# A transformer block with routed experts: rows of a token scattered by expert as they are finished, not gathered by a computed list

### Which function is being tuned?

```python
for i in range(H):                       # _L0_attn_ref
    att = jnp.einsum('btd,bsd->bts', q_rot, k_rot) * scale
    if cascade_bias is not None:
        att = att + cascade_w[i - 1] * cascade_bias
    att = jax.nn.softmax(jnp.where(causal, -jnp.inf, att), axis=-1)
    head_outputs.append(jnp.einsum('bts,bsd->btd', att, v[:, i]))
    cascade_bias = jnp.mean(att, axis=1, keepdims=True)
out = jnp.concatenate(head_outputs, axis=-1) @ Wproj
...
logits = x @ gate_w.T                    # _L0_ffn_ref, 16384 tokens
sel, rw = jnp.argmax(logits, -1), jax.nn.sigmoid(jnp.max(logits, -1))
for e in range(8):
    xs = x * (rw * (sel == e))[:, None]
    out = out + (xs @ w_up[e].T) * jax.nn.silu(xs @ w_gate[e].T) @ w_down[e].T
...
x = _layernorm(x + attention(x))
x = _layernorm(x + experts(x))
```

### What does the change do?

The row buffer in DRAM now has 8 regions, one for each expert, of 4096 + 128 rows. A finisher works out each token's place in its expert's region: a running count per expert (`base`) plus the token's rank in the quad, found by five products with a triangular and an all-ones matrix (`f_place`, `f_sum`). Four indirect DMAs of GpSimd per quad scatter the rows there (`f_send`), where one plain store of SyncE stood. Rows carry one more element, the token's number, which comes in with x and later gives the output's row. After the last quad of a group, 128 empty rows are stored behind each expert's last row (`r_pad`, eight plain stores by SyncE's queue, in the last group by ScalarE's); the chain of route stages shrinks, and a tile's rows are a plain block whose first row SyncE reads into a register (`t_gather`, before an indirect DMA of GpSimd). The route of a group no longer waits for the tiles of the group before to be placed; its tiles do. In the last group TensorE adds x to the projection by a product with the identity, and ScalarE may copy the sum where VectorE added; scatters are jobs of their own. The number of finishers in the first three groups stays 2.

```diff
-    ROW = C + 1
+    ROW = C + 2
+    CAP = GTOK + P
...
-    FIN = {g: 2 if g < GROUPS - 1 else QUADS for g in range(GROUPS)}
+    SOLO = 2
+    FIN = {g: SOLO if g < GROUPS - 1 else QUADS for g in range(GROUPS)}
...
+    def send_job(n):
+        return [Stage("f_send", (n, j), after=(("f_norm", (n, 3)), ("f_sum", n))) for j in range(4)]
...
-                job.append(Stage("f_x", n, after=(("f_store", group * QUADS + was[-1]),) if was else ()))
+                job.append(Stage("f_x", n, after=tuple(("f_send", (group * QUADS + was[-1], j)) for j in range(4)) if was else ()))
...
-                job += [Stage("f_pa", (n, two), hold=2.6, after=(("f_load", n),)), Stage("f_pb", (n, two)),
+                job += [Stage("f_pa", (n, two), hold=2.6, after=(("f_load", n),) + ((("f_early" if ahead else "f_x", n),) if last else ())), Stage("f_pb", (n, two)),
...
-                    Stage("f_hot", n, after=(("r_count", group - 1),))]
+                    Stage("f_hot", n, after=(("f_place", n - QUADS),)), Stage("f_weigh", n),
+                    Stage("f_place", n, hold=1.0), Stage("f_sum", n, frees=True)]
             job += [Stage("f_norm", (n, j)) for j in range(4)]
-            job += [Stage("f_weigh", n), Stage("f_store", n)]
+            if not last:
+                job += send_job(n)
...
-    ROUTE_OPS = 14
-    HOT = 4
+    ROUTE_OPS = 10
 
     def route_job(g):
-        all_hot = tuple(("f_hot", g * QUADS + q) for q in range(QUADS))
-        job = [Stage("r_count", g, hold=1.2, after=all_hot), Stage("r_copy", g, frees=True)]
-        job += [Stage("r_op", (g, k)) for k in range(ROUTE_OPS)]
-        job += [Stage("r_tile", (g, k)) for k in range(3)]
-        for m in range(GBLK // HOT):
-            job += [Stage("r_hot", (g, m), after=(("r_sum", (g, m - 2)),) if m >= 2 else ()),
-                    Stage("r_sum", (g, m), hold=0 if m else 9.0)]
-        job += [Stage("r_take", g, frees=True), Stage("r_ids", g)]
-        return job
+        return [Stage("r_op", (g, k), after=tuple(("f_sum", g * QUADS + q) for q in range(QUADS))) for k in range(ROUTE_OPS)]
+
+    def pad_job(g):
+        return [Stage("r_pad", (g, e), after=(("r_op", (g, 0)),)) for e in range(E)]
 
     def tile_job(g, r):
 
         tiles = list(range(r, TILES, RUN[g]))
         ahead = list(range(r, TILES, RUN[g - 1])) if g and r < RUN[g - 1] else []
-        stored = tuple(("f_store", g * QUADS + q) for q in range(QUADS))
+        stored = tuple(("f_send", (g * QUADS + q, j)) for q in range(QUADS) for j in range(4)) + tuple(
+            ("r_pad", (g, e)) for e in range(E)) + (("r_op", (g, ROUTE_OPS - 1)),)
         job = [Stage("t_gather", (g, tiles[0]),
-                     after=stored + (("r_ids", g),) + tuple(("t_stat", (g - 1, j)) for j in ahead[-1:]))]
+                     after=stored + tuple(("t_stat", (g - 1, j)) for j in ahead[-1:]))]
...
+                return "ACT" if s.kind == "x_load" and s.key == 0 or s.kind == "r_pad" and s.key[0] == GROUPS - 1 else MOVES[s.kind][0]
...
-                    begin(finish_job(GROUPS - 1, [(x_ - UNITS + 1) * (TB // 4) + q]), 0)
+                    n = (x_ - UNITS + 1) * (TB // 4) + q
+                    begin(finish_job(GROUPS - 1, [n]), n / QUADS)
+                    begin(send_job((GROUPS - 1) * QUADS + n), 1 + n / QUADS)
...
-                if ("finish", g) in waiting and not any(waiting["finish", g]) and not any(waiting.get(("tiles", g - 1), [])):
+                if ("finish", g) in waiting and not any(waiting["finish", g]):
                     del waiting["finish", g]
-                    waiting["route", g] = [begin(route_job(g), 1)]
-                if ("route", g) in waiting and not any(waiting["route", g]):
+                    waiting["route", g] = [begin(route_job(g), 1), begin(pad_job(g), 1)]
+                if ("route", g) in waiting and not any(waiting["route", g]) and not any(waiting.get(("tiles", g - 1), [])):
...
-        x2_rows = [nc.dram_tensor(f"x2_rows{g}", [GTOK, ROW], F32).ap() for g in range(GROUPS)]
+        x2_rows = [nc.dram_tensor(f"x2_rows{g}", [E * CAP, ROW], F32).ap() for g in range(GROUPS)]
...
+                        last, tile = q // QUADS == GROUPS - 1, 2 * two + j
                         for k in range(KT):
-                            tile = 2 * two + j
                             made = engine.matmul(room[:, j * C:(j + 1) * C], f.ho[:, k, tile * P:(tile + 1) * P],
-                                                 w_proj[:, k, :], start=(k == 0), stop=(k == KT - 1))
+                                                 w_proj[:, k, :], start=(k == 0), stop=(k == KT - 1 and not last))
+                        if last:
+                            pe.wait_ge(f.x_sig, 16 * FIN_OF[q][1])
+                            made = engine.matmul(room[:, j * C:(j + 1) * C], ident[:, :], f.x2[:, tile, 0:C], start=False, stop=True)
...
+                    elif kind == "f_place":
+                        q = n % QUADS
+                        pe.wait_ge(s["f_hot"], nth["f_hot", n])
                         wait_bank(pe, stage.before)
-                        for k in range(2):
-                            made = engine.matmul(room[:, k * GBLK * E:(k + 1) * GBLK * E], prefix[:, k * P:(k + 1) * P],
-                                                 onehot[:, :, :].rearrange("p n e -> p (n e)"), start=True, stop=True)
-                        made.then_inc(s["r_count"], 1)
-                    elif kind == "r_sum":
-                        g, m = n
-                        pe.wait_ge(s["r_hot"], nth["r_hot", n])
-                        if m == 0:
-                            wait_bank(pe, stage.before)
-                        for k in range(HOT):
-                            b = m * HOT + k
-                            made = engine.matmul(room[:, 0:2 * TILES], row_hot[:, m % 2, k, :],
-                                                 tile_hot[:, b, :, :].rearrange("p a t -> p (a t)"),
-                                                 start=(b == 0), stop=(b == GBLK - 1))
-                        made.then_inc(s["r_sum"], 1)
+                        engine.matmul(room[:, 0:5 * E], prefix[:, 0:P], onehot[:, q, :, :].rearrange("p b e -> p (b e)"),
+                                      start=True, stop=False, skip_group_check=True)
+                        for b in range(4):
+                            made = engine.matmul(
+                                room[:, (b + 1) * E:5 * E].rearrange("p (b e) -> p b e", e=E), prefix[:, P:2 * P],
+                                onehot[:, q, b:b + 1, :].broadcast_to([P, 4 - b, E]), start=False, stop=(b == 3),
+                                skip_group_check=True)
+                        made.then_inc(s["f_place"], 1)
...
+        def pad(line, engine, g, e):
+            line.wait_ge(s["r_pads"], g + 1)
+            first = engine.value_load(pad_i[0:1, g, e:e + 1], min_val=0, max_val=E * CAP - P)
+            engine.dma_start(x2_rows[g][bass.ds(first, P), :], no_token_d).then_inc(s_padded, 16)
...
+                    elif kind == "f_add":
+                        q, two = n
+                        f = finishers[FIN_OF[q][0]]
+                        act.wait_ge(s["f_add"], early["f_add"])
+                        act.wait_ge(s["f_pb"], nth["f_pb", n])
+                        engine.copy(f.x2[:, 2 * two:2 * two + 2, 0:C], room.rearrange("p (n c) -> p n c", n=2)).then_inc(s["f_add"], 1)
...
+                    elif kind == "f_sum":
+                        f = finishers[FIN_OF[n][0]]
+                        g, q = divmod(n, QUADS)
+                        now = len([k for k in range(g * QUADS, (g + 1) * QUADS) if nth["f_sum", k] < nth["f_sum", n]]) % 2
+                        ranks = room[:, 0:5 * E].rearrange("p (b e) -> p b e", e=E)
+                        dve.wait_ge(s["f_place"], nth["f_place", n])
+                        dve.wait_ge(s_dve, own[0])
+                        ev = chained(engine.tensor_tensor(f.logit[:, :, :], ranks[:, 0:4, :],
+                                                          base[:, now, g, :].unsqueeze(1).broadcast_to([P, 4, E]), ALU.add))
+                        chained(engine.tensor_tensor(base[:, 1 - now, g, :], ranks[:, 4, :], base[:, now, g, :], ALU.add))
+                        dve.wait_ge(s_dve, ev)
+                        ev = chained(engine.tensor_tensor(f.logit[:, :, :], f.logit[:, :, :], onehot[:, q, 0:4, :], ALU.mult))
+                        dve.wait_ge(s_dve, ev)
+                        ev = chained(engine.tensor_reduce(place[:, :], f.logit[:, :, :], AX.X, ALU.add))
+                        dve.wait_ge(s_dve, ev)
+                        engine.tensor_copy(place_i[:, g, 4 * q:4 * q + 4], place[:, :]).then_inc(s["f_sum"], 1)
...
+                        engine.tensor_copy(out_id[:, g, j:j + 1], r.xs[b][:, C + 1:ROW].bitcast(I32))
...
-                    elif kind == "t_gather":
-                        g, j = n
-                        r, (b, was) = runner_of(n), XS[n]
```

(107 more changed lines are left out.)

186 lines of the change are left out of this document (46 added, 140 removed).

### Where does the old version spend its time?

How to read it: one execution, slowest core, us unless ns; L and a number is a source line. 1 busy time by engine, 2 the same in 40 slices (tenths; PEclk the granted TensorE clock), 3 DMA queues, 4 the chain that set the end, 5 groups by cost and what they waited for, 6 DMA issues and landing times. The chain is left out here.

```text
span 3282.7 us, 95190 instructions
## 1 busy us (share of the span) xinstructions
PE 2939.5 (90%) x29668; PEld 1641.5 (50%) x29668; DVE 2741.0 (83%) x9904; ACT 3041.6 (93%) x8909; POOL 2138.0 (65%) x6194
## 2 busy tenths in 40 slices
PE   7898998998999889999999988999999998899965
PEld 3444444444545445555555544555555554455644
DVE  8777778787798888888899988789899888899865
ACT  4899999999999999999999999999999999999644
POOL 6667677776555566776666576678666565566357
PEclk9899999999999999999999999999999999999978
DMA  5333334233334324444453532454444342345465
GB/s 173 122 92 109 109 92 128 87 108 98 114 110 128 115 72 138 133 122 121 136 150 103 162 98 63 133 156 119 133 136 131 97 121 83 90 131 163 138 199 167
DMA packets 278427, 400.49 MB, mean 122 GB/s; under 512 B 62117, under 2 KB 177837, under 8 KB 277920
## 3 DMA queue, kind: packets, MB, share of 16 engines
q1 hardware_dynamic: 262672, 356.01, 36.3%
q0 software_dynamic: 14976, 37.34, 3.9%
q10 hardware_dynamic: 272, 1.05, 0.1%
HBM read 289.38 MB, written 104.40 MB: 120 GB/s over the span
## 5 line engine op out<-in xcount | busy, mean ns | idle before, releaser
L1445 ACT ACTIVATE att_a<-att_a,neg_max 128x128 f32<-128x128 f32 (+7 forms) x2048 | 1677.0, 819 | 30.6 <-DVE neg_max L1576 29.5
L1455 ACT ACTIVATE att_t<-scores 128x1024 f32<-128x1024 f32 (+7 forms) x2048 | 1409.2, 688 | 39.8 <-PE scores L1265 39.3
L1263 PE MATMUL scores<-q_stack,k_stack 104*128 104x512 bf16 (+3 forms) x3072 | 841.1, 332 | 130.2 <-ACT att_t L1455 109.9
L1281 PE MATMUL pv<-att_t,v_sb 128*32 128x256 f32 (+7 forms) x16384 | 722.8, 294 | 12.9 <-DVE o_sb L1607 8.4
L1576 DVE CUSTOM_DVE_ANT_0 att_a<-scores,window 128x512 f32<-128x512 f32 (+3 forms) x1020 | 592.3, 590 | 143.8 <-ACT att_a L1445 70.4
L1576 DVE CUSTOM_DVE_ANT_0 att_a<-side,window 128x512 f32<-128x512 f32 (+3 forms) x1028 | 586.2, 580 | 143.4 <-ACT att_a L1445 79.9
L1281 PEld LDWEIGHTS pv<-att_t,v_sb 128*32 128x32 f32 x16384 | 429.7, 109 | 354.5 <-issue 194.5
L1263 PEld LDWEIGHTS scores<-q_stack,k_stack 104*128 104x128 bf16 x3072 | 261.9, 98 | 518.8 <-ACT att_t L1455 326.8
L1455 ACT ACTIVATION_READ_ACCUMULATOR att_t<-scores 128x1 f32 x2048 | 508.6, 248 | 0.0
L1250 PE MATMUL scores<-k_stack,q_stack 99*128 99x512 bf16 (+3 forms) x1531 | 477.9, 334 | 33.2 <-DVE neg_max L1576 21.4
L1250 PE MATMUL side<-k_stack,q_stack 99*128 99x512 bf16 (+3 forms) x1541 | 475.4, 331 | 32.6 <-DVE neg_max L1576 14.5
(11 more groups left out here) (346 smaller groups left out, 5086.4 us busy)
## 6 DMA issues: line engine op xcount, KB each, us to landing
runner_r<-in_experts SPq DMA_DIRECT2D x137, 384.0 KB, 3.5
of_proj<-in_xt SPq DMA_DIRECT2D x49, 1024.0 KB, 5.8
qk_parts<-of_proj SPq DMA_DIRECT2D x128, 384.0 KB, 2.7
q_stack<-qk_parts SPq DMA_DIRECT2D x256, 96.0 KB
k_stack<-qk_parts SPq DMA_DIRECT2D x256, 96.0 KB
q_stack<-qk_parts SPq DMA_DIRECT2D x256, 64.0 KB
k_stack<-qk_parts SPq DMA_DIRECT2D x256, 64.0 KB
head_out<-o_sb SPq DMA_DIRECT2D x252, 64.0 KB
```

Of the source, the lines that this page charges most:

```text
L1263: engine.matmul(scores[:, c0:c1], ks[0:ROWS_B, j * P:(j + 1) * P], qs[0:ROWS_B, j * P + c0 - base:j * P + c1 - base], start=True, stop=True)
L1281: made = engine.matmul(pv[32 * c:32 * c + 32, 0:2 * P].rearrange("p (n r) -> p n r", r=STRIP)[:, j:TB, :], lhsT, w[:, 0:TB - j, c * STRIP: ...
L1445: engine.activation(taken, taken, EXP, scale=-1.0, bias=neg_max[:, n, i:i + 1], accum_out=row_sum[:, n, i:i + 1]).then_inc(s_exp_a, 1)
L1455: engine.activation(att_t[:, ring:ring + end - base], scores[:, base:end], EXP, accum_out=col_sum[:, n, j:j + 1]).then_inc(s_exp_b, 1)
```

### How long did it take before?

| | us |
|---|---|
| time, median of 3 runs (lowest, highest) | 3281.48 (3280.62, 3285.66) |
| the profiled execution: its time, its span | 3284.48, 3282.7 |
| ScalarE (ACT) busy | 3041.6 (93%) |
| TensorE (PE) busy | 2939.5 (90%) |
| VectorE (DVE) busy | 2741.0 (83%) |
| GpSimd (POOL) busy | 2138.0 (65%) |
| granted TensorE clock, mean | 0.977 |

### What happened to the run time?

The edit cost 0.71% of the run time.

| | kernel before | changed kernel |
|---|---|---|
| time, us: median (lowest to highest; runs) | 3282.42 (3279.41 to 3285.66; 8) | 3305.89 (3301.93 to 3308.58; 8) |
| ratio, 95% interval | | 1.0071, 1.006 to 1.0081 |
| the profiled execution: its time, its span | 3284.48, 3282.7 | 3310.31, 3308.3 |

The profiled execution of the changed kernel was 4.4 us above its median and that of the kernel before 2.1, so differences between the two traces are some 2 us larger than that of the medians (23.5 us).

A forecast was written before the change was run, and what follows sets the result against it. The prediction took ScalarE to bound the attention, then TensorE the finish and GpSimd's issue the tiles. Its terms, 3 - 4 + 5 + 27 = 31 us less, gave 3,250 us, between 3,222 and 3,276.

The forecast's parts named there:

- The attention: Up to about 3,060 us: VectorE relieved, GpSimd gathers traded for scatters, neither the limit; gain 0 to 8 us, likeliest 3.
- The products by the identity: Finish, last group: 32 products on TensorE cost 12 us at most, likeliest 7; charged 4 because VectorE is spared its additions.
- The start of the tiles: Last group's gathers: VectorE's matching chain goes, last scatters and eight stores of empty rows replace it; start about 5 us earlier.
- The tiles: From 3,150 us: 39 gathers moved to SyncE take 51 us off GpSimd; 27 us less after the next limits.
- The next limits take back half: Tiles: SyncE's 78 loads (about 86 us), TensorE's 85 us and the transfers leave some 100 us of 127.
- The rival named for a slower kernel: Tail: gathers and weight loads delay each other in SyncE's queue, 3.5 us a tile, 137 us; 3,295 us; slower had chance 0.06.

### Why was the prediction wrong?

It said 3250 us, 31 less; measured were 3305.89, 23.5 more.

**The main cause**, in two parts of one size: the gathers that now stand in SyncE's queue beside the attention, and the 32 products by the identity on a full TensorE, which make the last group's tiles start later. The large gain that was forecast in the tiles, 27 us, did not come at all. Leaving 109 of the gathers out of SyncE's queue in the first three groups, with every engine's order kept, brought the changed kernel from 3305.89 to 3294.9 us. Leaving the 32 products by the identity out, again at the same order, brought it to 3294.93. Both together brought it to 3283.8, where the kernel before took 3284.27 beside it. So the rest of the change, its costs and gains together, comes to nothing within the 0.2% that this comparison leaves open; single parts of it did move (the way from the last norm to the first gather became 7.2 us shorter, and without the products the last norm still came 6.4 us later than in the kernel before). Two limits of this: both figures hold for the order that the changed kernel has, and the products were left out with nothing in their place. With VectorE adding x instead, as in the kernel before, and the order drawn anew, the kernel took 3297.48 us, 8.4 less.

**The attention: "neither engine is the limit, so I count 0 to 8 us" of gain.** This step failed, and by what it asked: it looked at VectorE and GpSimd, which the change relieves, and not at SyncE, which it loads. SyncE has no busy time on the page, so it seems free. But its queue starts one transfer after another (a gather started at 1273.34 us, and the transfer of rowsT behind it, ready since 1270.77, at 1273.73), and the attention's small transfers of rowsT stand in it. In the changed kernel a gather held it for about 1.1 us, the transfers of rowsT (rows of one head that the next one needs) left late by 73.3 us in sum in place of 36.4, ScalarE's largest kind of wait grew from 24.5 to 39.9 us, and the attention ended at 3098.5 in place of 3082.1 us. The 11 us are shown; the path is shown in part only, as without the gathers the lateness fell to no less than 57.2 us. Putting all gathers on GpSimd's queue was no way out: 3318.95 us, with the attention ending at 3097.1. And the cost hangs on the order: with another order drawn and all gathers still in SyncE's queue, the attention ended at 3087.8 us (and the kernel took 3332.38, by its tail).

**The products by the identity: "likeliest 7, though VectorE is spared its additions, so I charge 4".** The mechanism was right and the size was off. TensorE was busy all 40 us from 3,099 to 3,139 in the changed kernel, so each of the 32 products took its full 0.43 us, 13.8 us in all, and without them the gathers came 11.3 us sooner and the kernel took 11.0 us less. The row used gave 388 ns and a bound of 12; the discount to 7 had nothing in the profile behind it. That VectorE is spared was worth something, as its 16 additions of 0.68 us left an engine that the kernel before had busy 44.86 of 50 us: with them back and the products gone the gain was 8.4 us, not 11.0. So the net charge was about 8 where 4 stood, as far as a run with another order in its tail can tell.

**The start of the tiles: 5 us earlier.** It came 27 us later in absolute time, 10.9 us later behind the attention. The chain from the last norm to the gather did become shorter, from 22.7 to 15.5 us, which is the 5 of the prediction and a little more. It was reckoned from the start that the kernel before had, as if nothing ahead of it could slip; 16.4 of the 27 us came with the attention's later end, and the products by the identity pushed the start by 11.3 more.

**The tiles: 27 us less, the largest term.** This step failed outright. The price of the gathers on GpSimd was about right: its busy time fell from 94.25 of 126 us to 57.85 of 125, and it had been full before. What failed is "The next limits take back half" and the "some 100 us" that remain of 127: they took back all. The time from that gather to the last output scatter was 124.9 us and became 123.4. The prediction gave SyncE's queue 78 loads at 1.1 us, 86 us, and some 100 us to the whole stretch. In the changed kernel that queue started 76 gathers and weight loads over 97.8 us, the first 56 of them 1.17 us apart in the mean, and the last output scatter started another 25.7 us behind the last load: together 123.5 us. Whether the queue sets that pace or only keeps it is not settled. With the last group's gathers on ScalarE's queue SyncE had room, and the stretch took 129.5 us; but the order was drawn anew, and ScalarE works on every tile. Two things are better known. The transfers are not the limit: at the same order, with a quarter of the weights in 35 of 39 tiles, the DMA engines' share fell from 0.62 to 0.41 and the stretch still took 119.8 us. And the order weighs more than any of this: with only the order redrawn the stretch took 162.8 us, and the tail of the kernel before went from 197.0 to 230.1 us. No engine is busy more than 85 of 125 us in the changed kernel, so the candidates are SyncE's queue and the chain of TensorE, ScalarE and VectorE through each tile in an order fixed ahead, with the output scatter and its landing, for which VectorE waited 8.0 us. No run left one of them out at the same order, so the cause stays open.

**The range** of 3222 to 3276 took the gain for certain and only its size for open. The rival named for a slower kernel, gathers and weights in one SyncE queue, named the right queue, but in the tail, at 137 us for the tiles: it cost 11 us in the attention, and the tiles took 123.4 us.

### What carries over to other kernels?

Work that is moved to an engine without a busy row isn't free: read that engine's own queue, find what stands in it that the bottleneck waits for, and price each added issue at the distance between starts (1.1 us here, where the row shows 0.35). Relieving a full engine pays only down to the next limit: add up the starts in the queue that takes the work over, and what the last piece still needs behind its load (97.8 + 25.7 us here), before a gain is counted. And where a program draws the order of all engines, a change of one cost estimate moved this kernel by 27 us, so a suspect is to be left out at the very same order before its cost is read.

### What did the runs show that was not expected?

- Loads addressed by a register start 1.1 us apart in SyncE's queue, though the row of each shows 0.34 us:

```profile
3188.53 0.34 SPq L2152 DMA_DIRECT2D v_sb<-x_rows  x1
3189.62 0.34 SPq L2152 DMA_DIRECT2D runner_r<-x_rows  x1
3190.72 0.34 SPq L2152 DMA_DIRECT2D v_sb<-x_rows  x1
```

- The same attention, with the same instructions in the same order on ScalarE, GpSimd and SyncE, ended anywhere from 3090.1 to 3098.5 us in five executions.
- The granted TensorE clock was 0.58 from 3,150 to 3,200 us in the changed kernel, where TensorE was busy only 25.30 of 50 us. From 3,200 to 3,283 it was 0.96, with 64.92 of 83 us busy, where the kernel before had 0.81 with 45.61. The stretch of the tiles was no shorter for it.
